# Negated row maxima into the query tile: one transfer on SyncE's queue in place of two on GpSimd's

**Profile.** How to read it: one execution, slowest core, us unless ns; L and a number is a source line. 1 busy time by engine, 2 the same in 40 slices (tenths; PEclk the granted TensorE clock), 3 DMA queues, 4 the chain that set the end, 5 groups by cost and what they waited for, 6 DMA issues and landing times.

```text
span 845.5 us, 14552 instructions
## 1 busy us (share of the span) xinstructions
PE 804.1 (95%) x4834; PEld 419.5 (50%) x4840; DVE 630.7 (75%) x1488; ACT 518.5 (61%) x1071; POOL 190.8 (23%) x265
## 2 busy tenths in 40 slices
PE   5998999899988999999999999999999999989997
PEld 3555755676756553444333433433333333267776
DVE  6786787748755898889988888999898983066563
ACT  4565154566744453666635676665767677958675
POOL 3698378414520131220000000000000000022120
PEclk9999999899999998999978999999999999999999
DMA  6701000100532112110040000000000000000000
GB/s 194 279 1 51 2 2 0 54 2 2 136 88 50 41 49 69 41 34 16 16 66 5 17 1 15 16 1 16 2 2 1 2 1 2 1 2 2 26 3 26
DMA packets 17519, 28.14 MB, mean 33 GB/s; under 512 B 3502, under 2 KB 14254, under 8 KB 16690
## 3 DMA queue, kind: packets, MB, share of 16 engines
q1 hardware_dynamic: 15538, 26.74, 11.0%
q10 hardware_dynamic: 872, 0.16, 0.1%
q0 software_dynamic: 1024, 0.13, 0.1%
HBM read 22.68 MB, written 7.09 MB: 35 GB/s over the span
## 4 chain that ended last, share of the span: by engine, by line
PE 85%; DVE 5%; POOL 3%; issue 3%; ACT 2%; DMA 2%; ACTq 0%; SPq 0%; DVEq 0%; POOLq 0%
PE psum L1747 17%; PE psum L1857 16%; PE psum L1840 15%; PE psum L1819 15%; PE psum L1595 5%; PE psum L1726 2%; PE psum L1803 2%; PE psum L1842 2%; PE psum L1821 2%; DMA qs_early<-mrow 1%; PE psum L1576 1%; PE psum L1594 1%; DVE fg L1482 1%; PE psum L1866 1%; PE psum L1584 1%
## 5 line engine op out<-in xcount | busy, mean ns | idle before, releaser
L1229 ACT ACTIVATE prob<-psum 128x512 f32<-128x512 f32 (+3 forms) x640 | 297.6, 561 | 158.1 <-PE psum L1840 89.8
L1517 DVE TENSOR_REDUCE mpart<-psum 128x1 f32<-128x512 f32 (+3 forms) x640 | 350.7, 603 | 50.3 <-PE psum L1819 23.9
L1857 PE MATMUL psum<-prob,vaug 128*9 128x512 f32 (+3 forms) x1280 | 152.5, 539 | 0.1
L1747 PE MATMUL psum<-hidH,fw 128*128 128x512 f32 x288 | 119.8, 416 | 8.3 <-issue 5.4
L1747 PE MATMUL psum<-hidL,fw 128*128 128x512 f32 x288 | 116.4, 404 | 0.0
L1492 DVE TENSOR_TENSOR hidL<-fg,hidH 128x512 fp32r<-128x512 f32 x64 | 45.1, 706 | 53.8 <-ACT hidH L1190 53.7
L1819 PE MATMUL psum<-ks_early,qs_early 72*128 72x512 bf16 (+1 forms) x224 | 79.5, 374 | 5.4 <-issue 3.0
L1840 PE MATMUL psum<-qs_early,ks_early 74*128 74x512 bf16 (+3 forms) x224 | 80.8, 376 | 3.1 <-DMA qs_early<-mrow 1.7
L1819 PE MATMUL psum<-ks_early,qs_late 72*128 72x512 bf16 (+1 forms) x224 | 78.4, 358 | 0.5 <-DVE mpart L1517 0.3
L1840 PE MATMUL psum<-qs_late,ks_early 74*128 74x512 bf16 (+3 forms) x224 | 71.2, 358 | 0.3
L1188 ACT ACTIVATE fg<-psum,cols 128x512 f32<-128x512 f32 x64 | 44.0, 688 | 42.7 <-PE psum L1747 41.1
(11 more groups left out here) (187 smaller groups left out, 1221.9 us busy)
## 6 DMA issues: line engine op xcount, KB each, us to landing
weight_rows<-in_mlp_w SPq DMA_DIRECT2D x1, 2816.0 KB, 12.4
fw<-weight_rows SPq DMA_DIRECT2D x2, 1408.0 KB, 8.3
qs_early<-part_rows SPq DMA_DIRECT2D x24, 96.0 KB
ks_early<-part_rows SPq DMA_DIRECT2D x6, 384.0 KB
qs_late<-part_rows SPq DMA_DIRECT2D x24, 96.0 KB
ks_late<-part_rows SPq DMA_DIRECT2D x6, 384.0 KB
rope<-in_rope SPq DMA_DIRECT2D x8, 256.0 KB, 3.3
part_rows<-qparts SPq DMA_DIRECT2D x12, 128.0 KB, 2.3
```

The lines of the kernel that those rows point to most:

```text
L1229: e.activation(prob[:, slot, lo:CH], psum[:, b, lo:CH], ACT.Exp, scale=SCALE).then_inc(read[b], 1)
L1517: e.tensor_reduce(mpart[:, s % 2, hh, t, k:k + 1], psum[:, b, 0:n], AX.X, ALU.max).then_inc(read[b], 1)
L1747: m = e.matmul(psum[:, b, :], wt, act, start=i == 0, stop=i == n - 1)
L1857: i = e.matmul(psum[32 * hh:32 * hh + DK + 1, b, lo:CH], vaug[:, k, G * g + hh, :], prob[:, slot, lo:CH], start=k == 0, stop=last, skip_gr ...
```

**Timings so far.**

- median of 3 runs: 839.39 us (838.82 to 843.41)
- profiled execution, its own time: 847.36 us
- its span: 845.5 us
- PE busy: 804.1 us, 95%
- DVE busy: 630.7 us, 75%
- ACT busy: 518.5 us, 61%
- POOL busy: 190.8 us, 23%
- granted TensorE clock, mean: 0.979
- chain that ended last, by engine: PE 85%; DVE 5%; POOL 3%; issue 3%; ACT 2%; DMA 2%
- `qs`<-`mrow` in that chain, page part 4: DMA qs_early<-mrow 1%

**Task.**

```python
x = x + 0.5 * _L0_ffn_ref(_layernorm(x), ...)      # 8 experts, top 1
x = x + _L0_attn_ref(_layernorm(x), ...)           # state space layer
x = x + 0.5 * _L0_ffn_ref(_layernorm(x), ...)
x = x + 0.5 * _L1_ffn_ref(_layernorm(x), ...)      # 128 -> 512 -> 512 -> 512 -> 128
x = x + _L1_attn_ref(_layernorm(x), ...)
x = x + 0.5 * _L1_ffn_ref(_layernorm(x), ...)

# _L1_attn_ref
q = _apply_rope(proj(Wq)); k = _apply_rope(proj(Wk)); v = proj(Wv)
scores = jnp.einsum('bhqd,bhkd->bhqk', q, k) / math.sqrt(D_K)
scores = jnp.where(causal, scores, -jnp.inf)
attn = jax.nn.softmax(scores, axis=-1)
ctx = jnp.einsum('bhqk,bhkd->bhqd', attn, v)
return ctx @ Wo.T
```

**Change tried.** The transfer from `mrow` to `qs` is issued by SyncE's sequencer and no longer by GpSimd's, and it is one of 8 rows to 2 (8 KB) where there were two of 4 rows to 1 (4 KB each). The semaphore counts follow. The cost table gives the stage 500 ns and 2000 ns until landing on SyncE's queue, where it gave 1100 and 2500 on GpSimd, so the scheduler makes all queues' orders anew, SyncE's with 16 more entries.

```diff
@@ stage_jobs
     if stage == "loadk":
         c, = a
-        landed = [(GPS, ("rows", NG * (c - 1)))] if c >= 2 else []
+        landed = [(SPQ, ("rows", NG * (c - 1)))] if c >= 2 else []
...
     if stage == "rows":
         s, = a
-        return [(PE, 450, [(DVE, ("tops", s))]), (DVE, 450, [(PE, key)] + ([(GPS, ("rows", s - 2))] if s >= 2 else []), 0, [key + (0,)]),
-                (GPS, 1100, [(DVE, key)], 2500)]
+        return [(PE, 450, [(DVE, ("tops", s))]), (DVE, 450, [(PE, key)] + ([(SPQ, ("rows", s - 2))] if s >= 2 else []), 0, [key + (0,)]),
+                (SPQ, 500, [(DVE, key)], 2000)]
     if stage == "score":
...
-        return [(PE, 4 + 0.42 * n + (59 if k >= TPC * c else 0), [(GPS, ("rows", s)), *behind] + [(SPQ, ("ones", q)) for q in range(c + 1)]),
+        return [(PE, 4 + 0.42 * n + (59 if k >= TPC * c else 0), [(SPQ, ("rows", s)), *behind] + [(SPQ, ("ones", q)) for q in range(c + 1)]),
@@ block.sync
+            def rows_out(s):
+                b, f = place["rows", s, 0]
+                e.wait_ge(read[b], f + 1)
+                e.dma_start(qs[s % QS][KR:KR + MR, :, :], mrow[:, s % 2, :]).then_inc(sem[f"mrows{s % QS}"], 16)
...
@@ block.gpsimd
-            def rows_out(s):
-                b, f = place["rows", s, 0]
-                e.wait_ge(read[b], f + 1)
-                for r in range(MR):
-                    e.dma_start(qs[s % QS][KR + r:KR + r + 1, :, :], mrow[G * r:G * (r + 1), s % 2, :]).then_inc(sem[f"mrows{s % QS}"], 16)
@@ waits on the transfer, in loadk, rows_out of VectorE and score
-                    e.wait_ge(sem[f"mrows{s % QS}"], 16 * MR * (s // QS + 1))
+                    e.wait_ge(sem[f"mrows{s % QS}"], 16 * (s // QS + 1))
```

More of the change, by code:

```diff
@@ L925, in out_store @@
                 e.dma_start(yout[:, tile_rows(c), :], X[:, tile_rows(c), :]).then_inc(sem["y_out"], 16)
-            does = {"skew": skew, "rope": rope_load, "ones": ones, "rsplit": rsplit, "loadk": loadk, "loadq": loadq, "out": out_store}
+            does = {"skew": skew, "rope": rope_load, "ones": ones, "rsplit": rsplit, "loadk": loadk, "loadq": loadq, "rows": rows_out, "out": out_store}
             for stage, *args in plan.engines[SPQ]:
@@ L1006, in rsplit @@
                 e.tensor_tensor(parts[:, 2, :], rt[:, 0, :], parts[:, 1, :], ALU.subtract).then_inc(sem["parts"], 1)
-            def rows_out(s):
-                b, f = place["rows", s, 0]
-                e.wait_ge(read[b], f + 1)
-                for r in range(MR):
-                    e.dma_start(qs[s % QS][KR + r:KR + r + 1, :, :], mrow[G * r:G * (r + 1), s % 2, :]).then_inc(sem[f"mrows{s % QS}"], 16)
             does = {"aggr": aggr, "mix": mix, "sum": total, "residual": residual, "skew": skewed_carry,
-                    "phase": phase, "keep": keep, "rsum": rsum, "rest": rest_of, "rsplit": rsplit, "rows": rows_out}
+                    "phase": phase, "keep": keep, "rsum": rsum, "rest": rest_of, "rsplit": rsplit}
             for stage, *args in plan.engines[GPS]:
@@ L1533, in rows_out @@
                 if s >= 2:
-                    e.wait_ge(sem[f"mrows{(s - 2) % QS}"], 16 * MR * ((s - 2) // QS + 1))
+                    e.wait_ge(sem[f"mrows{(s - 2) % QS}"], 16 * ((s - 2) // QS + 1))
                 e.wait_ge(filled[b], f + 1)
```

**After the run.** Slower: a run takes 0.72% more time than it did.

The kernel after takes 847.32 us (median of 9 runs, 843.54 to 852.65) against 839.39 us (9 runs, 834.47 to 849.97): ratio 1.0072, 95% interval 1.0042 to 1.0102. It is slower. The ratio and its interval are those on record; the quotient of the two medians alone would be 1.0094. The runs of one kernel spread by 1 to 2%, and the profiled execution of the kernel before was one of its long ones (span 845.5 us), so the two pages have nearly the same span and the difference must be read place by place. Part of this lies ahead of the attention: in the first 266 us the granted clock was 0.97 in the page before and 0.99 in the page after, which by an estimate from these two figures is about 5 us in favour of the page after.

The account below looks back on a forecast made before the run. TensorE was taken to bound the attention; issue savings, SyncE queue gains and losses and new waits were put at about zero in sum, giving 839.5 us, range 834.5 to 845.0, no change.

Parts of the forecast that it names:

- TensorE bounds the stage: Attention: TensorE is busy nearly all through it, and the chain of waits runs along it.
- the transfer stands on the chain at three steps only: Attention: the maxima's transfer is on the chain at three places, 2.82, 3.76 and 3.80 us long; TensorE idled 1.7 us.
- a late transfer would be felt at more steps: Attention: the scheduler believes in a landing 1.1 us earlier and puts score products earlier; new waits of some tenths.
- the strongest way to a slower kernel: Maxima behind query loads at four to six steps, TensorE waiting about 1.5 us more each: about 846 us.
- dropping the second issue saves 0.5 us a place and 1.6 us in all: Maxima transfer: the second issue, about half of the pair's 1.05 us, goes at three places if nothing else moves.
- usual landing: Maxima transfer: the usual landing of 1.6 us was expected to stay about the same on the other queue.
- at SyncE's queue the maxima gain where they stand first and lose where the loads do: SyncE's queue: standing first can gain about 2 us; behind loads, up to 2.2 us issue wait, then behind 288 KB.
- one place that gains 2 us, two that lose 1 us, and a few new waits of some tenths: about zero: Attention, effect of SyncE's queue order and earlier score products: these gains and losses come to about zero in sum.
- a wait costs its own length: Attention: the forecast added up waits of TensorE in us, such as 1.5 us at a step, without a clock term.

**Why the prediction was wrong.**

The main cause of the loss is one place in SyncE's queue. At s = 8 of the 16 attention steps the 8 KB transfer of the row maxima stands behind the three loads of a query tile. The maxima are ready at 427.06 us, the loads hold the sequencer until 429.59, and the first score product starts at 434.20, 7.14 us after the copy where it was 4.65. TensorE waits 3.28 us there instead of 0.79. With only these two entries exchanged and all else as in the kernel after, the kernel took 838.96 us where the kernel after took 848.14 us on the same chip: ratios to the kernel before 0.9945 and 1.0074. So the exchange gives back the whole loss and more; what is left over, 0.55%, is near the 0.44% that one transfer in place of two gained alone on GpSimd's queue.

- **That TensorE bounds the stage, and that the transfer stands on the chain at three steps only: right.** The same three steps wait after. What was forecast beside it, that a late transfer would be felt at more steps, did not come; the strongest way to a slower kernel was put at four to six steps of 1.5 us, and its 846 us came near the measured time by another route: three steps, one of them large.
- **That dropping the second issue saves 0.5 us a place and 1.6 us in all: right in the wait, too small in the time.** One transfer in place of two, on GpSimd's queue and with nothing else changed, took the waits from 1.75 to 0.42 us, 1.3 us less, and the time down by 0.44% (0.07 to 0.81), which is 3.7 us of 843.91. Its usual landing was 1.9 us and not 1.6; for SyncE's queue no run gives a usual landing, so whether that stayed the same, as was forecast, is open.
- **That at SyncE's queue the maxima gain where they stand first and lose where the loads do: the right mechanism.** The path from the copy of the maxima to the first score product fell by 0.7 us at s = 1, where the maxima stand first; behind the loads it grew by 0.2 us at s = 4 and by 2.5 us at s = 8.
- **The sum of these, "one place that gains 2 us, two that lose 1 us, and a few new waits of some tenths: about zero": this step failed.** The waits grew by 4.25 us, from 1.75 to 6.00, at the three old places and at no new one. The gain at s = 1 was 0.7 us and not 2, and was spent: the cost table promises a landing 1.1 us earlier, and the new order leaves TensorE 1.4 us less to do before it needs the maxima at s = 1, and 0.9 us less at s = 4. The loss at s = 8 was 2.5 us and not 1. With the new order and the old transfer the kernel is slower by 0.42% (0.07 to 0.76), and with the old order and the new transfer by 0.60% (0.32 to 0.88). Both parts cost, but each interval holds the whole 0.72% too, so their shares are not shown. The mean clock was as low with either (0.979 and 0.980) as with both (0.980).
- **That a wait costs its own length: the term of the clock was missing.** With the exchange at s = 8 the wait fell by 3.27 us and the time by 9.2 us. In the kernel after, TensorE was busy 2.00 us of 5 at full clock, and the next two stretches of 5 us ran at 0.51 and 0.50; with the exchange it was busy 4.09 us of 5 and the clock stayed at 1.00. Over all ten executions of each, the span times the missing share of the clock is 17.3 us against 9.3 us, 8.0 us less. With the wait of 3.27 us that is more than the 9.2 us, as about 1.1 us of the wait (435.00 to 436.13 us in its profile) lay in a stretch at half clock; how the 9.2 us divide is not shown. Nor does a long wait have to stand before a fall: in the profile of the kernel before, the clock fell to 0.52 and 0.50 at the same place behind a wait of 0.79 us. Against the kernel before, the clock's part is 17.3 us beside 12.4 us in the mean of its 19 executions. The Trainium skill, "TensorE: Matmul & The Clock Gate", section "Part 1: The HAM clock gate", says that the gate lets through either half or all of the pulses, as the array was busy of late; the trace agrees, with 1.00 (2.4 GHz) in the stretch before and 0.50 (1.2 GHz) in the one behind.

The Trainium skill, "DMA: Bandwidth & Descriptors", section "Issuing engines are not separate DMA queues", says that transfers of all issuing engines interleave on the same engines, and that another issuer saves only sequencer time, usually small beside the transfer. The trace agrees with the first part: at s = 4 the maxima took 3.76 us to land from GpSimd's queue behind fresh loads, where 1.6 us is usual. On the second this case is not the usual one: the sequencer's time was 2.1 us for three issues, beside a usual landing of 1.6 us for a 4 KB transfer of the maxima, and it is what cost at s = 8.

What stays open, beside the shares of queue and order: whether the exchange at s = 4 adds anything to that at s = 8. The intervals of the two overlap (0.9903 to 0.9968 and 0.9918 to 0.9971), and in the profile with both exchanges the clock still fell once at about 430 us without a wait for the maxima.

**What to carry to other kernels.**

A small transfer that the bounding engine waits for does not belong behind bulk loads in an in-order queue: the load's own wait and its issues are added to it, even when the small one is ready first. After moving work between queues, read the one place where the two meet, and compare the order there with the times of the trace; one pair of entries was worth 9.2 us of 848.14 here, 1.1%. When a scheduler plans from a cost table, a landing that is promised too early takes cover away from the wait; and a wait of TensorE can cost more than its length, when a stretch at half clock comes with it. Whether it does differs from one execution to the next, so compare the mean clocks of several.

**What the runs showed of the hardware.**

A wait of TensorE of 3.3 us came with about 10 us at half clock (0.51 and 0.50 in two stretches of 5 us, the first of which holds the end of the wait). So did a wait of 0.79 us in the profiled execution of the kernel before (0.52 and 0.50), and with the maxima first at s = 4 and 8 the clock fell to 0.50 in a stretch of 5 us with no wait for them. Most of the spread between runs of one kernel goes with the clock: the kernel after took 843.54 us at a mean clock of 0.986 and 852.65 us at 0.974. An issue on SyncE's queue took 0.62 to 0.72 us for the 8 KB transfer, longer than most on GpSimd's (usually 0.52 us for 4 KB, 0.54 to 0.56 us for 8 KB), but it starts at once: 0.03 us after the copy ends (278.86 to 278.89), where GpSimd starts 0.3 us after it (281.41 to 281.72). One transfer of 8 KB on GpSimd's queue landed in 1.9 us, where each of two of 4 KB took 1.6 us.
